# A four-layer graph network on one core: layer 2 gathers keys and values together, and its value pass is fed from a spilled copy

### What is the reference?

```python
# layer 1
agg = jax.ops.segment_sum(x[nbr], dst, num_segments=n)
out = x @ W1.T + b1 + agg / jnp.maximum(cnt, 1.0)[:, None] @ W2.T + b2
# layer 2
enh = node_features + 0.1 * query_emb[None, :]
Q, K, V = ((enh @ W + b).reshape(N, H, D) for W, b in ((Wq, bq), (Wk, bk), (Wv, bv)))
mod_k = K[src] + 0.2 * rel_w[edge_relations][:, None, :]
scores = jnp.einsum('ehd,ehd->eh', Q[dst], mod_k) / D ** 0.5
ex = jnp.exp(scores - segment_max(scores, dst)[dst])
w = ex / segment_sum(ex, dst)[dst]
agg = segment_sum(w[:, :, None] * V[src], dst)
msgs = jnp.where(deg[:, None, None] > 0, agg, V)
x = layernorm(msgs.reshape(N, H * D) @ Wo + bo + node_features) * gamma + beta
```

### Which lines change?

- `l2a` stores keys and values side by side in one table `tab_kv` (2 KB a row), by groups of five node blocks as they are computed, instead of two whole tables at the end of the dense work.
- The key pass gathers the 2 KB rows. SyncE writes the value half of each unit to `v_edges` in HBM, in edge order; a ring slot is also held until that write has landed. `sel` moves into the memory of the keys, so its clearing comes after they are stored.
- The value pass reads `v_edges` by plain transfers of SyncE, one a unit; GpSimd does nothing in it.
- In the value pass ScalarE weights the second tile of each unit, four operations of 64 columns; VectorE weights the first, and its two adds stand on either side of that.
- `DST_L1` is 60 instead of 96: 60 scatters in layer 1, 136 in `l2a`.

```diff
-DST_L1 = 24 * GROUP_DST
+DST_L1 = 15 * GROUP_DST
...
-def gather_rows(pool, table, index, rows, got, freed, per=1):
+def gather_rows(pool, table, index, rows, got, freed, per=1, spilled=None):
...
             pool.wait_ge(freed, (u + 1 - RING) * per)
+            if spilled is not None:
+                pool.wait_ge(spilled[k], u // RING * 16)
...
+def add_tile(dve, j, i, k, acc, sums, buckets, summed, added):
+
+    dve.wait_ge(summed, at(i, RING, k + 1))
+    wait_for(dve, added, at(i, RING * UT, k * UT + j))
+    row = acc[:, bass.ds(buckets[j], 1), :]
+    dve.tensor_tensor(row, row, sums[:, j, :].unsqueeze(1), ALU.add).then_inc(added, 1)
...
-        b["tab_k"] = nc.dram_tensor("tab_k", (N, D), F32).ap()
-        b["tab_v"] = nc.dram_tensor("tab_v", (N, D), F32).ap()
+        b["tab_kv"] = nc.dram_tensor("tab_kv", (N, 2 * D), F32).ap()
+        b["v_edges"] = nc.dram_tensor("v_edges", (128, NT, D), F32).ap()
...
-        rows = sb("rows", [128, RING, UT, D])
+        rows = sb("rows", [128, RING, UT, 2 * D])
...
-        sel = sb("sel", [128, RING, UT, 256])
+        sel = k_all[:, RING * UT:2 * RING * UT, :].rearrange("p (k j) d -> p k j d", k=RING)
...
-            sp.wait_ge(nodes_ready, 1)
-            sp.dma_start(b["tab_k"].rearrange("(p b) d -> p b d", b=NB), k_nodes[:]).then_inc(k_stored, 16)
-            sp.dma_start(b["tab_v"].rearrange("(p b) d -> p b d", b=NB), v[:, :, 0:D]).then_inc(v_stored, 16)
+            for g in range(NB // TG):
+                sp.wait_ge(dense[4], TG * 3 * (g + 2))
+                nodes = slice(g * TG, (g + 1) * TG)
+                to = b["tab_kv"].rearrange("(p b) d -> p b d", b=NB)[:, nodes, :]
+                sp.dma_start(to[:, :, 0:D], k_nodes[:, nodes, :]).then_inc(k_stored, 16)
+                sp.dma_start(to[:, :, D:2 * D], v[:, nodes, 0:D]).then_inc(v_stored, 16)
             sp.wait_ge(scattered, 1)
             sp.dma_start(c["record"][:, 1], rec_dst.rearrange("(l t) w -> l t w", t=NT)).then_inc(dst_loaded, 16)
+
+            def spill(i):
+                for k in range(RING):
+                    sp.wait_ge(got[k], at(i, 16 * UT, 16 * UT))
+                    sp.dma_start(b["v_edges"][:, bass.ds((i * RING + k) * UT, UT), :], rows[:, k, :, D:2 * D]).then_inc(spilled[k], 16)
+            each_round(sp, NIT, spill)
+            for k in range(RING):
+                sp.wait_ge(spilled[k], 16 * NIT)
...
-            gather_rows(pool, b["tab_k"], c["other"][:, 1], lambda k, j: rows[:, k, j, :], got, keys_ready)
+            gather_rows(pool, b["tab_kv"], c["other"][:, 1], lambda k, j: rows[:, k, j, :], got, keys_ready, spilled=spilled)
...
-            dve.memset(sel[:], 0.0)
...
+            dve.wait_ge(k_stored, 16 * (NB // TG))
+            step(dve.memset(sel, 0.0))
...
 layer_2_values:
+            def load(i):
+                for k in range(RING):
+                    wait_for(sp, weighted_ready, at(i, RING, k + 1 - RING))
+                    wait_for(sp, weighted_1, at(i, RING, k + 1 - RING))
+                    sp.dma_start(rows[:, k], b["v_edges"][:, bass.ds((i * RING + k) * UT, UT), :]).then_inc(got[k], 16)
+            each_round(sp, NIT, load)
...
-            gather_rows(pool, b["tab_v"], c["other"][:, 1], lambda k, j: rows[:, k, j, :], got, weighted_ready)
...
                     act.copy(weighted[:, k, :, D:D + H], score[:, bass.ds((i * RING + k) * UT, UT), :]).then_inc(weights_ready, 1)
+                    act.wait_ge(got[k], at(i, 16, 16))
+                    for hd in range(H):
+                        part = slice(hd * HD, (hd + 1) * HD)
+                        last = act.activation(weighted[:, k, 1, part], rows[:, k, 1, part], ACT.Copy,
+                                              scale=score[:, bass.ds((i * RING + k) * UT + 1, 1), hd])
+                    last.then_inc(weighted_1, 1)
...
+                    pe.wait_ge(weighted_1, at(i, RING, k + 1))
...
                     select(i, k, 2)
+                    lag = (i, k - BEHIND, acc, ps[0:NR, of_unit((k - BEHIND) % RING), 0:D + H], buckets[of_unit(k)], summed, added)
+                    adding = k >= BEHIND or not isinstance(i, int)
+                    if adding:
+                        add_tile(dve, 0, *lag)
...
+                    dve.tensor_tensor(weighted[:, k, 0, 0:D].rearrange("p (h d) -> p h d", h=H),
...
+                    if adding:
+                        add_tile(dve, 1, *lag)
```

More of the change, by code:

```diff
@@ L266, in load_buckets_before @@
     return load_buckets(nc, engine, bucket, i * RING * UT - behind * UT)
+def add_tile(dve, j, i, k, acc, sums, buckets, summed, added):
[3 more added lines that the diff above has]
+    dve.tensor_tensor(row, row, sums[:, j, :].unsqueeze(1), ALU.add).then_inc(added, 1)
 def add_unit(dve, i, k, acc, sums, buckets, summed, added):
[L271 to L274, removed]
+    for j in range(UT):
+        add_tile(dve, j, i, k, acc, sums, buckets, summed, added)
 def of_unit(k):
@@ L995, in layer_2_scores @@
         q = sb("q", [NR, NB, D])
-        k_nodes = sb("k", [NR, NB, D])
+        k_all = sb("k", [128, NB, D])
+        k_nodes = k_all[0:NR]
         stats = sb("stats", [NR, 3, NB])
@@ L1002, in layer_2_scores @@
         rel_wide = sb("rel_wide", [REL, H, HD])
-        rows = sb("rows", [128, RING, UT, D])
-        slots = rows[:].rearrange("p k j d -> p (k j) d")[0:NR, 0:TG, :]
-        sel = sb("sel", [128, RING, UT, 256])
+        rows = sb("rows", [128, RING, UT, 2 * D])
+        slots = rows[:].rearrange("p k j d -> p (k j) d")[0:NR, 0:TG, 0:D]
+        sel = k_all[:, RING * UT:2 * RING * UT, :].rearrange("p (k j) d -> p k j d", k=RING)
         sel_turned = k_nodes[:, 0:RING * UT, :].rearrange("p (k j) d -> p k j d", k=RING)
@@ L1019, in layer_2_scores @@
         got = [sem(f"got{k}") for k in range(RING)]
+        spilled = [sem(f"spilled{k}") for k in range(RING)]
         dst_loaded, v_stored, score_cleared, scored_1 = sem("dst_loaded"), sem("v_stored"), sem("score_cleared"), sem("scored_1")
@@ L1044, in _ @@
             pool.sem_inc(scattered, 1)
-            pool.wait_ge(k_stored, 16)
+            pool.wait_ge(k_stored, 16 * (NB // TG))
+            pool.wait_ge(v_stored, 16 * (NB // TG))
             pool.wait_ge(others_ready, 1)
-            gather_rows(pool, b["tab_k"], c["other"][:, 1], lambda k, j: rows[:, k, j, :], got, keys_ready)
+            gather_rows(pool, b["tab_kv"], c["other"][:, 1], lambda k, j: rows[:, k, j, :], got, keys_ready, spilled=spilled)
         @block.scalar
@@ L1070, in _ @@
             act.wait_ge(score_cleared, 1)
-            act.wait_ge(k_stored, 16)
+            act.wait_ge(k_stored, 16 * (NB // TG))
             take(0, 0, 0)
@@ L1132, in _ @@
             step(dve.tensor_scalar(empty[:], c["in_degree"][0:NR, 0:NB], 0.0, None, ALU.is_equal))
-            dve.wait_ge(v_stored, 16)
+            dve.wait_ge(v_stored, 16 * (NB // TG))
             for n in range(NB):
@@ L1171, in body @@
                     wait_for(dve, scored_1, at(i, RING, k + 1 - RING))
-                    dve.tensor_tensor(keys[:, k], rows[:, k], ps[:, 4 + k % 2].rearrange("p (j d) -> p j d", j=UT),
+                    dve.tensor_tensor(keys[:, k], rows[:, k, :, 0:D], ps[:, 4 + k % 2].rearrange("p (j d) -> p j d", j=UT),
                                       ALU.add).then_inc(keys_ready, 1)
@@ L1334, in layer_2_values @@
         dense = [sem(n) for n in ("filled", "turned", "turned_taken", "multiplied", "product_taken")]
-        sel_ready, weights_ready, weighted_ready, summed, added = (
-            sem(n) for n in ("sel_ready", "weights_ready", "weighted_ready", "summed", "added"))
+        sel_ready, weights_ready, weighted_ready, weighted_1, summed, added = (
+            sem(n) for n in ("sel_ready", "weights_ready", "weighted_ready", "weighted_1", "summed", "added"))
         got = [sem(f"got{k}") for k in range(RING)]
@@ L1343, in _ @@
             sp.dma_start(gamma[:], bcast_rows(t["L2_gnn_gamma"], NR)).then_inc(w_loaded, 16)
-        @block.gpsimd
-        def _(pool):
-            gather_rows(pool, b["tab_v"], c["other"][:, 1], lambda k, j: rows[:, k, j, :], got, weighted_ready)
+            def load(i):
[4 more added lines that the diff above has]
+            each_round(sp, NIT, load)
         @block.scalar
@@ L1389, in body @@
                     select(i, k, 2)
+                    lag = (i, k - BEHIND, acc, ps[0:NR, of_unit((k - BEHIND) % RING), 0:D + H], buckets[of_unit(k)], summed, added)
+                    adding = k >= BEHIND or not isinstance(i, int)
+                    if adding:
+                        add_tile(dve, 0, *lag)
                     wait_for(dve, summed, at(i, RING, k + 1 - RING))
[L1391 to L1399, removed]
+                    dve.wait_ge(got[k], at(i, 16, 16))
+                    dve.tensor_tensor(weighted[:, k, 0, 0:D].rearrange("p (h d) -> p h d", h=H),
+                                      rows[:, k, 0, :].rearrange("p (h d) -> p h d", h=H),
```

(4 more changed lines are left out.)

### What did one profiled run look like?

One profiled execution on the slowest core, in us unless ns is written; L12 is line 12 of the kernel. 1 busy time (PEld: TensorE's weight loads), 2 busy tenths in 40 slices (PEclk: granted clock), 3 DMA queues, 4 the chain that ended last, 5 costly groups with the idle time before them and its releaser, 6 DMA issues. The chain is left out here.

```text
span 4540.0 us, 72139 instructions
## 1 busy us (share of the span) xinstructions
PE 2949.7 (65%) x12873; PEld 1962.2 (43%) x12874; DVE 3200.9 (71%) x8865; ACT 1721.6 (38%) x8080; POOL 2933.5 (65%) x2869
## 2 busy tenths in 40 slices
PE   0311666566677249999946767658677777576674
PEld 0210444233345236777733434445465656343342
DVE  7876444555556448999977777642399999877776
ACT  2000444577771005666610000011299999500000
POOL 1787777477777757777737777300177777577774
PEclk9855555799999679999966676778899999766765
DMA  1111000333331013333423333210166666433333
GB/s 64 30 20 33 10 1 1 100 105 105 105 104 28 15 66 98 103 103 103 99 57 104 103 104 104 45 34 34 65 184 184 184 184 184 109 104 103 103 104 92
DMA packets 163512, 394.40 MB, mean 87 GB/s; under 512 B 63387, under 2 KB 75085, under 8 KB 162330
## 3 DMA queue, kind: packets, MB, share of 16 engines
q0 software_dynamic: 143264, 351.72, 28.4%
q1 hardware_dynamic: 20020, 38.91, 2.4%
q10 hardware_dynamic: 170, 3.20, 0.2%
HBM read 364.76 MB, written 28.84 MB: 87 GB/s over the span
## 5 line engine op out<-in xcount | busy, mean ns | idle before, releaser
L179 POOL DMA_INDIRECT l3b_rows<-tab_dst,edge_others x440 | 496.6, 1129 | 522.6 <-SPq L106 388.8
L244 POOL DMA_INDIRECT rec_src<-front_src_sorted,front_src_place x416 | 464.1, 1116 | 211.7 <-issue 131.9
L179 POOL DMA_INDIRECT l2c_rows<-tab_v,edge_others x440 | 423.6, 963 | 192.5 <-issue 92.9
L179 POOL DMA_INDIRECT l_rows<-tab_h,edge_others x440 | 416.8, 947 | 188.1 <-issue 131.6
L1680 PE MATMUL l3b_ps<-l_hid_src,l3b_sel_turned 126*128 x1760 | 443.1, 394 | 141.6 <-DVE l3b_hid L1710 141.4
L1655 ACT ACTIVATE l3b_hid<-l3b_hid 128x129 f32<-128x129 f32 x1760 | 519.8, 297 | 36.6 <-DVE l3b_hid L1716 32.1
L179 POOL DMA_INDIRECT l2a_rows<-tab_k,edge_others x440 | 416.4, 946 | 178.8 <-issue 88.4
L1784 PE MATMUL l3c_ps<-l3c_weighted,l3c_sel 128*125 128x260 f32 x880 | 388.0, 591 | 205.9 <-DVE l3c_sel L235 99.7
L179 POOL DMA_INDIRECT l3c_rows<-tab_feats,edge_others x440 | 426.7, 970 | 133.9 <-issue 89.7
L1368 PE MATMUL l2c_ps<-l2c_weighted,l2c_sel 128*125 128x260 f32 x880 | 392.0, 595 | 181.2 <-DVE l2c_weighted L1393 156.2
L1680 PEld LDWEIGHTS l3b_ps<-l_hid_src,l3b_sel_turned 126*128 126x128 f32 x1760 | 317.4, 190 | 230.4 <-issue 192.7
(11 more groups left out here) (359 smaller groups left out, 7012.0 us busy)
## 6 DMA issues: line engine op xcount, KB each, us to landing
l_rows<-tab_h,edge_others POOLq DMA_INDIRECT x440
l2a_rows<-tab_k,edge_others POOLq DMA_INDIRECT x440
l2c_rows<-tab_v,edge_others POOLq DMA_INDIRECT x440, 2.8
l3b_rows<-tab_dst,edge_others POOLq DMA_INDIRECT x440
l3c_rows<-tab_feats,edge_others POOLq DMA_INDIRECT x440, 2.8
rec_src<-front_src_sorted,front_src_place POOLq DMA_INDIRECT x416, 2.1
tab_dst<-l3a_dst_out SPq DMA_DIRECT2D x5, 1259.8 KB
rec_dst<-dst_sorted,dst_place POOLq DMA_INDIRECT x196, 2.1
```

The source lines that it names most:

```text
L179: pool.indirect_dma_start(rows(k, j), None, table, bass.IndirectOffsetOnAxis(ap=index[:, tile:tile + 1], axis=0)).then_inc(got[k], 16)
L244: pool.indirect_dma_start(rec, bass.IndirectOffsetOnAxis(ap=place[:, k:k + 1], axis=0), records[:, k, :], None).then_inc(group_done[n % 2] ...
```

### What were the times without the change?

| what | value |
|---|---|
| median of 3 runs | 4542.01 us |
| profiled execution, its time | 4541.76 us |
| profiled execution, its span | 4540.0 us |
| busy: PE, DVE, ACT, POOL | 2949.7, 3200.9, 1721.6, 2933.5 us |
| 196 scatters of `rec_dst`, first and last start | 1389.1, 1672.8 us |
| dense work of l2a, first and last transpose | 1557.2, 1627.6 us |
| `edge_records` read back, start and length | 1678.6, 10.9 us |
| key pass, first and last of 440 gathers | 1705.0, 2268.0 us |
| value pass, first and last of 440 gathers | 2327.8, 2884.1 us |
| layer 3's score pass, first and last of 440 gathers | 3273.9, 3903.4 us |
| landing of a value gather, min/median/max | 2.7/2.8/7.0 us |

### What did the forecast say?

It took GpSimd's gathers to pace both edge passes of layer 2, and VectorE to limit the value pass after the change. Value pass, key pass and start summed as 4542 - 160 + 85 - 8 = 4459 us, range 4390 to 4530.

### What happened to the run time?

Change in run time: -2.7%.

The changed kernel takes 4411.41 us (median of 4 runs, 4409.45 to 4423.97) against 4538.07 us for the kernel before in the same session: a ratio of 0.9725, 95% interval 0.9702 to 0.9749. Its profiled execution spans 4408.2 us, 131.8 us less than the 4540.0 of before.

What follows compares the result with a forecast made beforehand.

Steps and rivals of the forecast that it cites:

- All three signs: Layer 2: value pass minus 160 us, key pass plus 85 us, start of layer 2 minus 8 us.
- The value pass, forecast at minus 160 us: Layer 2's value pass: plain loads replace GpSimd's gathers, VectorE becomes the limit, 220 units take 396 us instead of 557.
- The forecast's 1.8 us a unit: Value pass: VectorE's 2.08 us a unit less one weighting of 0.42 leaves 1.66; with other waits 1.8 us.
- The key pass, forecast at plus 85 us: Layer 2's key pass: 2 KB gathers, full transfer engines and the wait for spills make it 650 us instead of 566.
- 1.48 us a gather: Key pass: time taken for each gather, against 1.43 us from GpSimd's 1129 ns and 0.30 us between gathers.
- gathers of 2 KB rows cost GpSimd 1129 ns: Key pass: gathers of this size cost GpSimd 1129 ns instead of 946, as seen in layer 3.
- the transfer engines would be full at the old pace: Key pass: doubled gathers use a DMA share of about 0.70 and the spill adds some 0.30.
- the ring also waits for each spill to land: Key pass: the ring of gathered rows also waits for each spill to land; within the 1.48 us a gather.
- the key pass before run at the pace of GpSimd's gathers: Key pass before the change: GpSimd's gathers set the pace, about 2.57 us a unit, with little slack beside it.
- The start of layer 2, forecast at minus 8 us: Before the first key gather: tables stored early take their stores and the value masking off the end, minus 8 us.
- The forecast's other half: Start of layer 2: with 60 scatters layer 1 ends some 40 us sooner, but the 36 moved keep GpSimd as late.

### Why was the prediction right, and where its steps were not?

**The total.** 4459 us were forecast in a range of 4390 to 4530, and 4411.4 were measured against 4538.1 before. Three stretches of layer 2 make it up in the profiles: the value pass became 184.3 us shorter, the key pass 74.5 longer, and the time up to the first key gather 14.7 shorter; all the rest changed by 7.3 us. All three signs were forecast; how near the single sums came is in part luck, as told below. The main cause of the gain is that the value pass no longer goes at the pace of GpSimd's gathers. They took 2.53 us a unit of two tiles; now plain loads feed it and VectorE sets 1.70 us.

**The value pass, forecast at minus 160 us, measured at minus 184.3.** The limit was named rightly, and its size was taken too high. With both tiles weighted by VectorE again, but the values still loaded, the pass took 428.8 us: freeing it from GpSimd, with the two adds of a unit set apart, is worth 127.5 of the 184.3 us, and the second tile on ScalarE the other 56.8. The adds were not set apart in a run of their own. As long as GpSimd gathered, that could bring little: its gathers start 1.25 us apart at the least, which makes 549 of the pass's 556.3 us. With the gathers gone, it may hold some 50 of the 127.5 us (an estimate: in the kernel before, the second add of a unit starts 0.57 us after the first, and without a wait it would be 0.34, over 220 units).

The forecast's 1.8 us a unit was 1.66 us of VectorE's work and 0.14 us of waits. Measured are 1.44 us of work (254.56 us in 177 units) and 0.26 us of idle time, so two errors partly cancelled. The work was too high because it was added up by groups of operations, 2.08 us a unit before the change, in which time that two operations share counts twice; VectorE's row of the same 158 units has 301.66 us, 1.91 a unit. Operations shown with 0.42 us each start every 0.34 us when they follow directly.

The forecast did not mention TensorE in this pass. Before, it was busy 278.49 us in 158 units, 1.76 us a unit, at a granted clock of 0.66; at that length it would have been the limit and not VectorE's 1.70 (an estimate). In the changed kernel it is 1.19 us a unit (211.08 us in 177), at a clock of 0.95. That the clock would rise was not forecast, and here the forecast was lucky.

ScalarE's own part, four activations of 336 ns, waits 121 us for loads in the whole pass, but nobody waits long for ScalarE: TensorE 3.4 us in 177 units.

**The key pass, forecast at plus 85 us, measured at plus 74.5.** The sum was close, and that is luck: two of its three reasons fell. Of its 1.48 us a gather, 1.43 were GpSimd's own cost (1129 ns and 0.30 us to the next), which measured 951 ns and 0.30, or 1.25 us. The pass took 1.45 us a gather because GpSimd waits for the other 0.20, for which the forecast had 0.05.

- The forecast said that gathers of 2 KB rows cost GpSimd 1129 ns, as in layer 3. They cost 951 ns. With the 2 KB gathers kept and the spill left out (the write of the values to HBM), the key pass took 560.8 us, against 563.0 with 1 KB rows.
- It said that the transfer engines would be full at the old pace. They nearly are: with the same spill bytes written from a tile that nobody waits for, the DMA share was 0.96 at 308 GB/s (0.70 and 0.30 had been added up). But that cost nothing, since the pass took 561.4 us. The share alone was no reason for a slower pass.
- It said that the ring also waits for each spill to land. That is needed for the loss, but not enough: with the wait kept and a sixteenth of the bytes, the pass took 563.8 us.

What costs the 74.5 us is the two together. A ring slot goes from issue through gather, spill and back to issue; there are four slots of two gathers, so at the old pace of 1.28 us a gather a round trip may last 10.3 us. The gathered rows of the changed kernel land in a median of 4.6 us, those without any spill in 3.7, and the 1 KB rows of the value pass before in 2.8. The spill can only leave after that, and it shares engines that are 0.89 busy. The semaphore events of the traces tell the whole trip. These are medians over the units whose first gather starts between 1800 and 2200 us, from that gather to the landed spill. The second gather starts 1.25 us after the first, and the spill is issued 0.2 us after both have landed:

| kernel | both gathers landed, after the second starts | spill landed, after it is issued | whole trip | slot used again after |
|---|---|---|---|---|
| changed kernel | 4.9 us | 4.2 us | 10.6 us | 11.6 us |
| same traffic, nothing held | 5.2 us | 4.7 us | 11.3 us | 10.2 us |
| held, a sixteenth of the spill's bytes | 3.7 us | 3.2 us | 8.3 us | 10.2 us |
| spill sent by tiles | 4.6 us | 3.9 us (second half) | 9.9 us | 11.1 us |

In the changed kernel the next gather into the slot starts 0.74 us after the spill has landed in 59% of the units, so there the spill is what it waited for, and GpSimd waits 105 us for spills in the pass. With nothing held, the slot is used again before its trip is over, which only that run may do. With the small spill the trip is over 2.0 us before the slot is used again. That the spill lands late because of the load and not by its size alone is an estimate: the value pass's loads of the same 256 KB land in 2.7 us at a DMA share of 0.57, and with 2.7 in place of 4.2 us the trip would fit. With the spill sent by tiles, each as soon as its gather has landed, the same bytes cost 24.0 us less in the pass and the kernel took 4382.6 us.

The forecast also had the key pass before run at the pace of GpSimd's gathers. That is not shown: TensorE was busy for all of 400 us there, and GpSimd waited 40.8 us of them for VectorE. The two gathers of a unit start 1.25 us apart, so GpSimd alone could have gone at 1.25 instead of 1.28 us a gather. For the loss it does not matter, since TensorE has gaps only once the spill is held at full size.

The Trainium skill, page "DMA: Bandwidth & Descriptors", section "Latency and other measured facts", gives HBM's access latency as 0.2 us on average and 2 us at high load; the same page of the Trainium skill, section "Anatomy of one DMA — SWDGE (gpsimd) path", says that most of a transfer's fixed time is the receipt of its write. That agrees in direction with the landings above, which grow from 3.7 to 4.6 us for the same gather between DMA shares of 0.71 and 0.89. The Trainium skill, "DMA: Bandwidth & Descriptors", section "Where 436 GB/s comes from", puts the HBM side's limit for one core near 358 GB/s; the highest rate here, 308 GB/s, stays under it.

**The start of layer 2, forecast at minus 8 us, measured at minus 14.7.** The step was right in kind, and its size was taken too low: the early stores do it. The trace below shows the wait that went, and the moved scatters, put back alone, changed nothing. In the kernel before, VectorE's masking of the values waited 36.1 us for the store of `tab_v`:

```profile
L1135 DVE TENSOR_SCALAR l_v<-l_v,l2a_empty x25: 347/348/354, 1694.7 to 1701.0; 125x256 f32<-125x256 f32 x25
its engine sat idle before it (us, times) until:
  DMA tab_v<-l_v: 36.1, 1
```

It ran until 1701, and the first gather followed at 1705.0. After the change masking is over by 1617 us and the read-back of the records is what is waited for. The forecast's other half held too: with 96 scatters in layer 1 instead of 60, and everything else changed, the first gather started at 1690.0 instead of 1690.3 us. Layer 1 ends some 47 us later then (the dense work of layer 2 starts at 1555.0 instead of 1508.0), and none of it matters, since the last scatter starts at the same time, 1679.5 and 1679.8 us. The forecast had it as late as in the kernel before; it is 7 us later than there (1672.8), and the 14.7 us are what is left after that.

The old stores moved 123 GB/s at a DMA share of only 0.34. By the Trainium skill, "DMA: Bandwidth & Descriptors", section "Why a DMA increments its semaphore by 16 and not by 1", such a transfer uses the largest number of engines, up to 16, that divides the slowest dimension of both its sides: 5 for 125 partitions. By that rule an estimate is 5 of 16, 0.31, and the trace agrees, with the scatters' share of 0.03 beside it.

### What carries over to other kernels?

A ring slot that a second transfer reads has a longer round trip, and whether that costs anything is decided by the trip under the load that the kernel itself makes. Compare (slots x time of a unit) with issue, gather landing and write-back landing at the new DMA share (here 10.3 us against 10.6 and the 0.74 us to the next gather), and don't add up shares alone: 0.96 busy engines were free here as long as nobody waited for them. If it doesn't fit, send the second transfer in smaller pieces as soon as each is there. When an engine sets the pace by issuing transfers for data that were already fetched once, a copy in the order of use lets an idle queue bring them back; the pass then drops to its next limit. What moving an operation off that next engine brings is at most its start-to-start distance (0.34 us here, of which 0.26 were seen), not its shown length (0.42). Look at the third engine too: by the estimate above, TensorE at its old clock would not have kept up.

### What did the runs show that was not expected?

- GpSimd's cost of one indirect gather of 128 rows does not depend on whether a row is 1 or 2 KB: 946 and 951 ns. Layer 3's mean of 1130 ns for rows of 2064 bytes has a median of 948 ns: in the changed kernel 202 of its 440 gathers take over 1000 ns, most of them some 1320; why, no run here tells. So the mean was no price of a 2 KB gather.
- Two causes that are each free cost 74.5 us together: 561.4 us with the traffic alone, 563.8 with the hold and a small spill, 637.5 with both.
- 128x256 operations of VectorE that are shown with 0.42 us each start every 0.34 us, and removing one operation of six in a unit brought 0.26 us a unit.
- TensorE's granted clock in the value pass rose from 0.65 to 0.96 (200 us from 2400 us on), 0.50 being the lower of its levels, as the units came faster: it was 0.65 at 2.53 us a unit, 0.90 at 1.96 (both tiles weighted by VectorE) and 0.96 at 1.70. TensorE was busy 140 us of the 200 before and after alike, with 315 matmuls before and 474 after. The mean matmul of the pass fell from 595 to 432 ns.
